# A graph network's third phase rebuilt, and the roots and dense-row scaling of its attention phase put on ScalarE

### Which function is being tuned?

```python
x = _layernorm(x + L0(x, edges))   # MLP messages on the edges, mean over the edges, MLP on the node, inner layer norm
x = _layernorm(x + L1(x, edges))   # 4-head attention over the incoming edges and the node itself
x = _layernorm(x + L2(x, edges))   # h = relu(sum over edges of norm * sum_b coef[etype, b] * (x[src] @ v_b) + x @ loop_weight)
x = _layernorm(x + L3(x, edges))   # two spline convolutions
def _layernorm(x, axis=-1, eps=1e-05):
    m = jnp.mean(x, axis=axis, keepdims=True)
    v = jnp.var(x, axis=axis, keepdims=True)
    return (x - m) / jnp.sqrt(v + eps)
```

### What does the change do?

- First phase: the output bias is no longer added by a three-row matmul into each PSUM half; it is added to the transposed rows as ScalarE copies them, and taken out of the hidden layer's bias once at the start.
- Attention phase: the root moves from GpSimd's power to a ScalarE square root and a VectorE reciprocal; the multiplication of the two dense blocks by the root moves from VectorE (one instruction for a block) to ScalarE (one for each of a block's 8 rows), ahead of the slot block's 8 rows.
- Third phase: written anew. Both kinds of block are evacuated by ScalarE with Relu, TensorE adds the edge sums through an identity matmul, GpSimd adds the residual to every block, PSUM has three output banks in a ring, normalising is spread over the turns, some dense blocks come after the last edges, and the selection matmuls run in bf16 (the 8 columns of relation coefficients as three bf16 parts).

```diff
...
-                    pe.matmul(o[:, :], one3[:, :], K["b_u2"][:, :], start=True, stop=False)
                     pe.wait_ge(rt_ready, 2 * n + h + 1)
                     for j in range(4):
                         r = slice((4 * h + j) * C, (4 * h + j + 1) * C)
-                        pe.matmul(o[:, j * C:(j + 1) * C], XT[n % XR][:, r], K["center"][:, :], start=False, stop=False)
-                        q = pe.matmul(o[:, j * C:(j + 1) * C], RT[n % 2][:, r], K["wu2"][:, :], start=False, stop=j == 3)
+                        pe.matmul(o[:, j * C:(j + 1) * C], XT[n % XR][:, r], K["center"][:, :], start=True, stop=False)
+                        q = pe.matmul(o[:, j * C:(j + 1) * C], RT[n % 2][:, r], K["wu2"][:, :], start=False, stop=True)
...
-                    act.activation(half(XT[n % XR], h), turn_bank[("x", n, h)][:, :], ACT.Copy).then_inc(xt_ready, 1)
+                    act.activation(half(XT[n % XR], h), turn_bank[("x", n, h)][:, :], ACT.Identity, bias=bias_x[:, 0:1]).then_inc(xt_ready, 1)
...
-                def roots(b, width):
-                    pool.wait_ge(v_ready, b + 1)
-                    if b >= 2:
-                        pool.wait_ge(sn_ready, b - 1)
-                    pool.tensor_tensor(rstd[b % 2][:, 0:width], var[b % 2][:, 0:width], half_[:, 0:width], ALU.pow).then_inc(pw_ready, 1)
...
+                def roots(n):
+                    b, w = plan.slot(n), slice(0, (place(n) + 1) * RB)
+                    act.wait_ge(v_ready, b + 1)
+                    act.activation(std[b % 2][:, w], var[b % 2][:, w], ACT.Sqrt, bias=eps[:, 0:1], scale=1.0 / C).then_inc(pw_ready, 1)
...
                 def normalise(n):
                     sl = plan.slot(n)
                     act.wait_ge(r_ready, sl + 1)
+                    act.wait_ge(copied, 2 * dense_before(n))
                     b, at = sl % 2, place(n) * RB
+                    for m in range(n - place(n), n):
+                        for j in range(RB):
+                            row, k = Y[m % YR][:, j * C:(j + 1) * C], place(m) * RB + j
+                            ins = act.activation(row, row, ACT.Copy, scale=rstd[b][:, k:k + 1])
+                        ins.then_inc(dn_ready, 1)
                     for j in range(RB):
                         row = Y[n % YR][:, j * C:(j + 1) * C]
                         ins = act.activation(row, row, ACT.Identity, bias=shift[b][:, j:j + 1],
...
+                    if n is not None and plan.slot(n - 2) is not None:
+                        roots(n - 2)
+                    for q in quads:
                         if q >= 1:
...
-                    own(dve.tensor_tensor(var[b % 2][:, at:at + RB], t2[:, :], t3[:, :], ALU.add))
-                    v = var[b % 2][:, 0:at + RB]
                     up_to(dve, red_done, dense_before(n))
-                    dve.tensor_scalar(v, v, 1.0 / C, LN_EPS, ALU.mult, ALU.add).then_inc(v_ready, 1)
+                    dve.tensor_tensor(var[b % 2][:, at:at + RB], t2[:, :], t3[:, :], ALU.add).then_inc(v_ready, 1)
 
                 def finish(n):
                     sl = plan.slot(n)
                     b, at = sl % 2, place(n) * RB
+                    w = slice(0, at + RB)
                     dve.wait_ge(pw_ready, sl + 1)
                     up_to(dve, sn_ready, sl - 1)
+                    own(dve.reciprocal(rstd[b][:, w], std[b][:, w]))
                     dve.scalar_tensor_tensor(shift[b][:, :], mean2[b][:, :], -0.5, rstd[b][:, at:at + RB],
                                              ALU.mult, ALU.mult).then_inc(r_ready, 1)
-                    for m in range(n - place(n), n):
-                        dve.wait_ge(copied, 2 * dense_before(m) + 2)
-                        y = rows3(Y[m % YR])
-                        dve.tensor_tensor(y, y, by_row(rstd[b][:, place(m) * RB:(place(m) + 1) * RB], RB), ALU.mult)\
-                            .then_inc(dn_ready, 1)
...
+    def bases_phase():
+
+        s = Phase("p2")
...
+        for r in range(GROUPS):
+            if r and r % 3 == 0:
+                steps += [(("dense", next(dense)), [2 * r]), (("slot", r - 1), [2 * r + 1])]
+            else:
+                steps += [(("dense", next(dense)), [2 * r]), (("dense", next(dense)), [2 * r + 1])]
+                if r:
+                    steps.append((("slot", r - 1), []))
+        steps += [(("dense", next(dense)), []) for _ in range(2)] + [(("slot", GROUPS - 1), [])]
+        steps += [(("dense", next(dense)), []) for _ in range(6)] + [(("slot", GROUPS), [])]
+        steps += [(("dense", b), []) for b in dense]
+        SL, YR, XR, ER = 7, 10, 2, 4
...
+            norm_at[n] = max(batches[k][-1] + 5 + i, norm_at.get(n - 1, 0))
...
+        out_bank = lambda n, h: psum[2 + (2 * n + h) % 3]
+        message_bank = lambda t: psum[5 + t % 3]
...
+            (rel_rows,), sel = ring("rel_rows", 4 * P, 1, BF16), ring("sel", 4 * P, 2, BF16)
+            wide_rel, onehot = ring("wide_rel", 4 * P, 2, BF16), ring("onehot", 4 * P, 2, BF16)
...
+                def add_x(n):
+                    pool.wait_ge(copied, 2 * n + 2)
+                    pool.wait_ge(x_got[n % SL], plan.loaded_all[n])
+                    pool.tensor_tensor(Y[n % YR][:, :], Y[n % YR][:, :], X[n % SL][:, :], ALU.add).then_inc(x_added, 1)
...
+                def output(n, h):
+                    sl, o = plan.slot(n), out_bank(n, h)
+                    up_to(pe, copied, 2 * n + h - 2)
+                    pe.wait_ge(xt_ready, 2 * n + h + 1)
+                    if sl is not None:
+                        if sl == GROUPS:
+                            pe.wait_ge(j_done, 1)
+                        else:
+                            pe.wait_ge(acc_ready, GT * (sl + 1))
+                        pe.matmul(o[:, :], K["ident"][:, :], group3(sl)[:, 4 * h:4 * h + 4, 0:C], start=True, stop=False)
+                    for j in range(4):
+                        ins = pe.matmul(o[:, j * C:(j + 1) * C], XT[n % XR][:, (4 * h + j) * C:(4 * h + j + 1) * C], K["loop"][:, :],
+                                        start=sl is None, stop=sl is None or j == 3)
+                    ins.then_inc(o_ready, 1)
...
+                def mix(g):
+                    bank = take(("mix", g, 0), (cf_ready, g + 1))
+                    pe.wait_ge(oh_ready, g + 1)
+                    for k in range(4):
+                        for part in range(3):
+                            ins = pe.matmul(bank[:, k * 2 * BASES:(k + 1) * 2 * BASES], onehot[g % 2][:, k * P:(k + 1) * P],
+                                            K["arb3"][:, part * 2 * BASES:(part + 1) * 2 * BASES], start=part == 0, stop=part == 2)
+                    ins.then_inc(c_done, 1)
...
+                def evacuate(n, h):
+                    if h == 0:
+                        up_to(act, stored[n % YR], n // YR, 16)
+                    act.wait_ge(o_ready, 2 * n + h + 1)
+                    act.activation(half(Y[n % YR], h), out_bank(n, h)[:, :], ACT.Relu).then_inc(copied, 1)
...
+                for n in range(END):
+                    normed = normed_in(n)
+                    if n < nb:
+                        copy_x(n, 0)
+                        copy_x(n, 1)
+                    if 0 <= n - 2 < nb:
+                        evacuate(n - 2, 0)
+                    for q in quads_at(n):
+                        edge_copy(q)
+                    if 0 <= n - 2 < nb:
+                        evacuate(n - 2, 1)
+                    if n - 4 in batch_end:
+                        roots(*batch_end[n - 4])
+                    normalise(normed[:-1], range(RB))
+                    normalise(normed[-1:], range(0, 4))
+                    if mixed_at(n) is not None:
+                        copy_mix(mixed_at(n))
+                    if spread_at(n) is not None:
+                        copy_rel(spread_at(n))
+                    normalise(normed[-1:], range(4, RB))
...
+                for n in range(END):
+                    for q in quads_at(n - 1):
+                        weigh(q)
+                        add(q)
+                    if 0 <= n - 3 < nb:
+                        statistics(n - 3)
+                    if n - 4 in batch_end:
+                        inverse(*batch_end[n - 4])
+                    if plan.slot(n + 2) == GROUPS:
...
-    for kind in ("bases", "first", "second"):
+    for kind in ("first", "second"):
...
```

More of the change, by code:

```diff
@@ L152, in _build @@
     one3 = const("one3", P, 3, BF16)
+    arb3 = const("arb3", 3 * 2 * BASES, P, BF16)
     b_hid = const("b_hid", 2 * C, 3, BF16)
-    b_u2 = const("b_u2", 4 * C, 3, BF16)
     b_gat = const("b_gat", 2 * (C + HEADS), 3, BF16)
@@ L161, in _build @@
     b_s2 = const("b_s2", 4 * C, 3, BF16)
-    bias_u, bias_us, eps = const("bias_u", 1), const("bias_us", 1), const("eps", 1)
+    bias_u, bias_us, eps, bias_x = const("bias_u", 1), const("bias_us", 1), const("eps", 1), const("bias_x", 1)
     zero, rel_of = const("zero", C), const("rel_of", 1)
@@ L362, in _build @@
```

(32 more changed lines are left out.)

323 lines of the change are left out of this document (added).

### What does the profiler show before the change?

One profiled execution on the slowest core, in us unless ns is written; L12 is line 12 of the kernel. 1 busy time (PEld: TensorE's weight loads), 2 busy tenths in 40 slices (PEclk: granted clock), 3 DMA queues, 4 the chain that ended last, 5 costly groups with the idle time before them and its releaser, 6 DMA issues. The chain is left out here.

```text
span 8160.9 us, 96573 instructions
## 1 busy us (share of the span) xinstructions
PE 5658.2 (69%) x29462; PEld 4186.9 (51%) x29462; DVE 4920.7 (60%) x12589; ACT 3528.1 (43%) x8197; POOL 4116.3 (50%) x3750
## 2 busy tenths in 40 slices
PE   2777887888875466666666777777599999445443
PEld 2555565655654344444444555555477776334332
DVE  5555565555646366666666777777566665545444
ACT  1455555555544233333333555555455555122222
POOL 3455555555550666666653444444344442666665
PEclk9888888888877667777777888888799999767766
DMA  1222222222321233333333444444377776333321
GB/s 54 79 95 91 93 95 94 96 93 90 99 71 69 77 122 125 125 125 123 125 136 111 148 145 147 146 146 146 131 250 252 255 257 228 131 100 113 104 99 60
DMA packets 352322, 1029.79 MB, mean 126 GB/s; under 512 B 96733, under 2 KB 100351, under 8 KB 351809
## 3 DMA queue, kind: packets, MB, share of 16 engines
q1 hardware_dynamic: 238656, 850.50, 29.0%
q0 software_dynamic: 113152, 173.09, 8.1%
HBM read 506.51 MB, written 524.59 MB: 126 GB/s over the span
## 5 line engine op out<-in xcount | busy, mean ns | idle before, releaser
L1704 POOL DMA_INDIRECT p_xs<-T,etypei x1176 | 1180.1, 1004 | 1190.4 <-PE bank L1788 705.3
L707 POOL DMA_INDIRECT p_xs<-in_x,src x392 | 425.1, 1085 | 903.6 <-PE bank L764 688.6
L1943 ACT ACTIVATE p_Y<-p_Y,p_shift,p_rstd 128x128 f32<-128x128 f32 x1584 | 618.9, 487 | 0.0
L1811 PE MATMUL bank<-k_ident,p_X 128*128 128x128 f32 x2768 | 433.0, 303 | 265.0 <-ACT p_XT L1897 185.7
L1935 ACT ACTIVATE p_std<-p_ss,k_eps 128x8 f32<-128x8 f32 (+1 forms) x198 | 59.4, 300 | 1228.4 <-DVE p_ss L2109 586.5
L2025 DVE SCALAR_TENSOR_TENSOR p_run<-p_acc,keep,bank 128x128 f32<-128x128 f32 x782 | 271.8, 348 | 479.1 <-DMA T<-p_L 275.2
L1788 PE MATMUL bank<-k_ident,p_xs 128*128 128x128 f32 x1176 | 234.4, 335 | 462.0 <-ACT p_ext L1902 260.3
L795 PE MATMUL bank<-k_center,p_XT 128*128 128x128 f32 x2368 | 542.7, 313 | 14.4 <-issue 14.2
L1803 PE MATMUL bank<-k_sw,p_ext 128*128 128x256 f32 x1568 | 477.4, 452 | 86.8 <-DVE p_acc L2027 46.6
L1811 PEld LDWEIGHTS bank<-k_ident,p_X 128*128 128x128 f32 x2768 | 367.7, 157 | 314.1 <-issue 294.4
L714 POOL DMA_INDIRECT p_X<-in_x,dst_gather x393 | 411.8, 1048 | 214.6 <-issue 122.1
(11 more groups left out here) (408 smaller groups left out, 15398.2 us busy)
## 6 DMA issues: line engine op xcount, KB each, us to landing
p_X<-T SPq DMA_DIRECT2D x494, 512.0 KB
T<-p_Y SPq DMA_DIRECT2D x346, 512.0 KB
SUMS<-p_acc SPq DMA_DIRECT2D x245, 544.0 KB
T<-p_L SPq DMA_DIRECT2D x148, 512.0 KB
p_X<-in_x SPq DMA_DIRECT2D x98, 512.0 KB
T<-p_H SPq DMA_DIRECT2D x98, 512.0 KB
out_x<-p_Y SPq DMA_DIRECT2D x98, 512.0 KB
p_R<-T SPq DMA_DIRECT2D x50, 512.0 KB
```

Of the source, the lines that this page charges most:

```text
L707: pool.indirect_dma_start(xs[q][:, (t % 2) * C:(t % 2 + 1) * C], None, x, at(src, t)).then_inc(got[q], 16)
L1704: pool.indirect_dma_start(xs[q % ER][:, j * C:(j + 1) * C], None, table, at(srcm, t)).then_inc(got[q % ER], 16)
L1811: ins = pe.transpose(psum[h][:, j * C:(j + 1) * C], X[n % SL][:, (4 * h + j) * C:(4 * h + j + 1) * C], K["ident"][:, :])
L1943: ins = act.activation(row, row, ACT.Identity, bias=shift[k % 2][:, i * RB + j:i * RB + j + 1], scale=rstd[k % 2][:, i * RB + j:i * RB + j ...
```

### How fast was the old version?

| | |
|---|---|
| median of 3 executions | 8126.03 us (8095.29 to 8172.6) |
| profiled execution, time | 8162.53 us |
| profiled execution, span | 8160.9 us |
| TensorE busy | 5658.2 us, 69% |
| VectorE busy | 4920.7 us, 60% |
| GpSimd busy | 4116.3 us, 50% |
| ScalarE busy | 3528.1 us, 43% |
| mean granted TensorE clock | 0.813 |

### Faster or slower?

Change in run time: +1.9%.

The changed kernel takes 8281.47 us (median; 8267.93 to 8310.23), the kernel before 8123.15 us in the same comparison. The ratio is 1.0187, with an interval of 1.0161 to 1.0213: slower, where a gain was forecast. The profiled executions, one of each kernel, have spans of 8302.0 and 8160.9 us, so they differ by 141.1 us.

The account below looks back on a forecast made before the run. It took a TensorE-VectorE-ScalarE chain to bound the attention phase, and VectorE and TensorE, near their limits but taking turns, the third. Terms 215 - 270 - 55 = -110 us gave 8015 us, range 7750 to 8220.

Parts of the forecast that it names:

- The step that taking the root off GpSimd buys nothing: Attention phase: GpSimd's root is not on the period's chain, so taking 4.19 us off GpSimd there buys nothing.
- The step that 16 more rows on ScalarE cost 4.4 us a period, 215 us: Attention phase: 16 rows on ScalarE's chain, 6.4 us less slack, lose 4.4 us in each of 49 periods, about 215 us.
- the 2 us of slack: Attention phase: some 2 us a period subtracted from the 6.4 us that 16 more ScalarE rows were to take.
- The step that VectorE is relieved of the slot block's sums and Relu and the third phase gains 270 us: Third phase: VectorE sheds 44.9 and 42.9 us in 1000, turns overlap, a period falls from 30 to 24.5 us, saving 270.
- The assumption on density: Third phase: VectorE's remaining work would be about 90% dense, giving a period of about 24.5 us.
- The step that leaving out the first phase's bias matmuls gives 55 us: First phase: 296 bias matmuls at most 0.38 us each, 112 us on TensorE; about half, 55 us, should show.
- The strongest way to a loss: Dense rows cost 9 us a period with ScalarE table switches, third phase gains only 150 us: about 8360 us; slower by over 1% 0.15.

### Why was the prediction wrong?

The forecast was 8015 us; the kernel took 8281.47 us, 1.9% more than before. By phases the forecast was +215 in the attention phase, -270 in the third and -55 in the first, -110 in all; the profiled executions show +190, -44 and -31, and +26 of scatter in phases that the change leaves alone. Two steps failed: the gain of the third phase, which alone is 226 us of the miss, and the claim that taking the attention phase's root off GpSimd does nothing.

The main cause of the loss: in the attention phase, two costs now lie in series on the chain from one period to the next (49 periods of two dense blocks and one slot block). One is the 16 dense rows on ScalarE, 4.78 us ahead of the copies that TensorE waits for. The other is a wait for TensorE's dense output beside GpSimd's gathers of the row map, eight a period with 4-byte elements: ScalarE idles for 5.9 us a period ahead of squaring that output, 1.4 us before. Together they lengthen the phase by 190 us, 3.9 us a period; that is less than their sum, as other waits shrank (ScalarE's idle time ahead of the exponential of the edge weights from 13.4 to 4.9 us a period). What the rebuilt third phase gains, 44 us, doesn't pay for it. Take away either one and the loss is gone: with the rows back on VectorE the phase took 1680.3 us, with the rows moved behind the copies 1737.3, and with the gathers left out 1732.9, against 1947.6 in the changed kernel and 1757.7 before. TensorE's clock isn't the cause: from 2900 to 4100 us its mean granted clock was 0.71 before, 0.69 in the changed kernel and 0.65, the lowest, with the gathers left out.

**The step that taking the root off GpSimd buys nothing.** This step failed. The reading behind it was sound as far as it went: nobody waited for the end of the root. But GpSimd issues its DMA gathers in order, and the root held back the eight gathers of the row map until the dense outputs had been made. Without it, they are issued while TensorE makes just the output that the chain needs. Keeping GpSimd's root in its place with its result unread took 152 us off the attention phase of the changed kernel, and the wait ahead of the squares fell from 5.9 to 1.0 us a period. Alone, the move of the root saves 77 us (1680.3 against 1757.7); with the rows it costs 209 us (1947.6 against 1738.3). An engine that no one waits for still decided when transfers ran.

**The step that 16 more rows on ScalarE cost 4.4 us a period, 215 us.** The phase's +190 us is near the forecast, but by luck: it is not what the rows cost by themselves. With the root on ScalarE the rows cost 267 us, 5.5 us in each of 49 periods. With the root on GpSimd the same rows at the same place cost nothing (1738.3 us against 1757.7). The terms were off too: the 16 rows took 4.78 us, not 6.4, and the 2 us of slack that was taken off came from no row. Why they cost nothing there was not tried. The likely reason, read from the traces, is that in the kernel before the transposes behind the copies stand beside the map gathers, and that the rows only let the gathers run off first: of TensorE's signals over 1200 us, counted as in the last section, 355 of 562 came late before, and 100 of 567 with the root on GpSimd and the rows on ScalarE.

**The step that VectorE is relieved of the slot block's sums and Relu and the third phase gains 270 us.** This step failed, and it is the largest miss, 226 us. The assumption on density was close: VectorE was busy for 868 of 1000 us, 87% where 90% was assumed (82% over the whole phase). What was wrong was VectorE's work. It was to fall by the two groups that were taken out, 44.9 and 42.9 us in 1000; over the whole phase it rose instead, from 1126.01 us busy to 1162.88. (The forecast's own rows didn't give its period either: 77.87% of 30 us less these groups is 20.7 us, at 90% a period of 23.0 us and not 24.5, a still larger gain.) The change gives GpSimd the residual add of the slot blocks, 148 adds of 2.36 us instead of 98, and VectorE's instructions with two SBUF inputs take longer beside such an add: four accumulations took 4.13 us beside one and 1.51 us alone. That was so before, too: the accumulations averaged 609 ns in both kernels. New is that the adds now also meet the pair sums (33 of 306 in 1000 us, none of 276 before; their mean rose from 416 to 656 ns) and the combining of the statistics' means (from 201 to 1075 ns). With the adds left out the third phase took 1222.7 us, 242 us less than before, and VectorE was busy for 915.83 us of it: 247 us less than with the 148 adds, an estimated 1.7 us for each. Leaving them out also takes their own time off the way from the Relu to the layer norm, so the shorter phase isn't shown to be VectorE's alone. The Trainium skill, "SBUF — State Buffer", section "Who interferes with whom", says that a VectorE instruction with two SBUF inputs contends with a GpSimd instruction that reads SBUF, and that one with at most one SBUF input, outside the modes that use two ports, does not. The trace agrees: 4.13 against 1.51 us for the first kind, and 277 and 278 ns with and without the adds for the statistics, which have one input.

**The step that leaving out the first phase's bias matmuls gives 55 us.** TensorE's busy time did fall, from 1299.56 to 1220.60 us in the 1600 us from 600 to 2200, but that stretch didn't get faster: VectorE ran 800 of the phase's 1184 statistics instructions in it before and 792 after (792 to 808 in all seven kernels with the new first phase). The matmuls that went took 421 ns each there, more than the 0.38 us that was called the most. The attention phase still began 31 us earlier, at 2610.4 us, and at 2581.2 to 2632.2 us in the other six, against 2641.0 before; where that comes from isn't shown.

**The strongest way to a loss** was named as 9 us a period for the dense rows, with table switches between root and exponential on ScalarE, and a gain of only 150 us in the third phase, which made 8360 us. That total was the nearer one, but by luck: its terms are 441 us lost and 150 gained where 190 and 44 were measured, and the switches aren't the cause. Two loads of 1.283 us a period stand in the changed kernel, and the same loads stand in the kernel with the map gathers left out, whose attention phase took 1732.9 us. The Trainium skill, "ScalarE: Activation LUTs", section "What ACT_TABLE_LOAD costs", gives the same 1283 ns for a load; the trace agrees.

What stays open is how the map gathers hold TensorE's results up. The runs show that they do, by their absence and by their delay, not by which part of the chip; as the ends of matmuls are modelled in the profile, they don't show either whether the matmuls or only their signals come late.

### What carries over to other kernels?

An instruction on an engine that no one waits for can be the pacemaker of the transfers behind it; before it is taken away, ask what its engine issues next and what that will run beside. Price a VectorE instruction together with what GpSimd does at the same time: work handed from VectorE to GpSimd can come back as waits where VectorE reads two SBUF inputs, and a new order of turns can bring together instructions that never met before. And try the parts of a change separately and together: here each part of the attention change alone was no loss, the pair lost 190 us, and the changed kernel with the dense rows left on VectorE took 0.983 of the time before (0.978 to 0.989).

### What did the runs show of the hardware?

- The matmuls of a dense output were recorded as ended at 3534.44 us, and ScalarE, which waited for nothing else, began 4.90 us later. TensorE's instructions of 2900 to 4100 us that signal can be sorted by whether a map gather began near their recorded end (4 us before it to 0.5 us after) and whether many large transfers (over 40 packets of 2 KB or more) started in the 2 us before it. Counted is how many signals came over 2 us after the recorded end; signals and records are paired in order, and the 4 to 14% of records that find no signal are left out:

| kernel | gathers and transfers | gathers alone | transfers alone | neither |
|---|---|---|---|---|
| after | 111 of 133 | 12 of 45 | 0 of 64 | 2 of 305 |
| no map gathers | | | 0 of 243 | 2 of 352 |
| before | 222 of 253 | 114 of 142 | 0 of 87 | 19 of 80 |
| root back on GpSimd, rows on ScalarE | 63 of 85 | 35 of 121 | 0 of 101 | 2 of 260 |

  So late results go with the small gathers and not with large transfers alone, and the kernel before had even more of them, but not on the squares that its chain waits for (1.4 us a period). Its 19 late signals beside neither all had a GpSimd gather of table rows near them. A recorded end of TensorE's is to be checked against its consumer's start.
- A GpSimd add of 128x1024 elements, 2.36 us, cost VectorE an estimated 1.7 us in the third phase. TensorE's mean granted clock there was 0.87 with the adds and 0.96 without them, where TensorE was busy for 77% and 84% of the time.
